# Sharing image 1's statistics between three engines, and a reordered turn, in a fused group-norm and gating kernel

**Trace summary.** The page is one execution under the profiler, slowest core; times in us unless marked ns, Lnnn a source line. Parts: engine busy times, 40 slices in busy tenths (PEclk is TensorE's granted clock), DMA queues, the critical chain, the costliest instruction groups (busy, mean ns, idle before and its releaser), DMA issues.

```text
span 228.1 us, 2857 instructions; the slowest of 8 cores (223.5 to 228.1 us)
## 1 busy us (share of the span) xinstructions
PE 171.8 (75%) x1060; PEld 89.9 (39%) x1060; DVE 187.8 (82%) x250; ACT 105.5 (46%) x78; POOL 82.7 (36%) x99
## 2 busy tenths in 40 slices
PE   0666556652978989698989899389799999999720
PEld 0333223331535445355555454125444443544200
DVE  0487778877487999999999999974999999999940
ACT  2000000000014755554545463533799999999770
POOL 0000000000012844443535352350587778777700
PEclk9999999998599999999999999956999999999995
DMA  6999999999999949998999999404457777887788
GB/s 211 292 306 335 338 333 351 341 333 328 348 330 333 363 196 289 368 323 302 336 352 274 352 254 381 198 19 167 185 247 302 323 329 303 342 335 309 299 365 164
DMA packets 10237, 67.61 MB, mean 296 GB/s; under 512 B 1264, under 2 KB 1264, under 8 KB 2544
## 3 DMA queue, kind: packets, MB, share of 16 engines
q1 hardware_dynamic: 9936, 67.11, 83.6%
q10 hardware_dynamic: 288, 0.32, 0.6%
HBM read 33.88 MB, written 33.55 MB: 296 GB/s over the span
## 4 chain that ended last, share of the span: by engine, by line
DVE 32%; DMA 24%; PE 16%; issue 12%; ACT 11%; POOL 2%; SPq 0%; ACTq 0%; DVEq 0%
DMA ring<-x 24%; DVE bn L423 14%; DVE ring L518 7%; PE ps_s L621 6%; DVE ring L513 5%; ACT dcomp L370 5%; PE ps_w L634 5%; DVE maskb L497 4%; ACT ring L383 4%; PE ps_w L569 2%; POOL dcomp L322 1%; PE ps_h L607 1%; PE ps_f L584 1%; POOL small L316 1%; ACT dcomp L375 1%
## 5 line engine op out<-in xcount | busy, mean ns | idle before, releaser
L423 DVE BATCH_NORM_STATS2 bn<-ring 128x6 f32<-128x512 f32 x128 | 80.2, 691 | 18.7 <-DMA ring<-x 18.7
L322 POOL TENSOR_TENSOR dcomp<-dcomp,maskb 128x512 f32<-128x512 f32 x62 | 70.6, 1160 | 60.3 <-DVE maskb L497 60.3
L634 PE MATMUL ps_w<-dcomp,wout 64*128 64x512 f32 x256 | 71.5, 629 | 10.0 <-DVE ring L513 5.5
L383 ACT ACTIVATE ring<-ring,small 128x2048 f32<-128x2048 f32 x30 | 60.1, 2004 | 37.3 <-DVE ring L513 24.7
L518 DVE SCALAR_TENSOR_TENSOR ring<-ring,small,ps_w 128x1024 f32<-128x1024 f32 x43 | 54.5, 1276 | 6.3 <-PE ps_w L634 6.1
L569 PE MATMUL ps_w<-ring,par 128*64 128x256 f32 x256 | 35.5, 425 | 27.4 <-DMA ring<-x 20.5
L370 ACT ACTIVATE dcomp<-ps_s,par 128x1024 f32<-128x1024 f32 x31 | 37.0, 1195 | 7.7 <-PE ps_s L621 7.7
L621 PE MATMUL ps_s<-gates,wide 64*128 64x256 f32 x256 | 36.0, 397 | 2.9 <-ACT gates L363 0.7
L634 PEld LDWEIGHTS ps_w<-dcomp,wout 64*128 64x128 f32 x256 | 24.2, 190 | 31.4 <-POOL dcomp L322 18.2
L569 PEld LDWEIGHTS ps_w<-ring,par 128*64 128x64 f32 x256 | 18.6, 150 | 43.0 <-DMA ring<-x 27.2
L621 PEld LDWEIGHTS ps_s<-gates,wide 64*128 64x128 f32 x256 | 25.7, 190 | 23.0 <-issue 19.7
(11 more groups left out here) (44 smaller groups left out, 29.7 us busy)
## 6 DMA issues: line engine op xcount, KB each, us to landing
ring<-x SPq DMA_DIRECT2D x30, 1024.0 KB, 12.7
out<-ring SPq DMA_DIRECT2D x30, 1024.0 KB, 4.3
ring<-x SPq DMA_DIRECT2D x4, 512.0 KB, 13.0
out<-ring SPq DMA_DIRECT2D x3, 512.0 KB, 5.7
out<-ring SPq DMA_DIRECT2D x2, 256.0 KB, 6.4
par<-packed ACTq DMA_DIRECT2D x1, 283.5 KB, 10.5
par<-packed ACTq DMA_DIRECT2D x1, 32.0 KB, 6.1
```

The lines of the kernel that those rows point to most:

```text
L322: nc.gpsimd.tensor_tensor(d, d, maskb[:, g % MASKS, n], ALU.mult).then_inc(compared, 1)
L383: nc.scalar.activation(chunk(g), chunk(g), ACT.Identity, bias=bias).then_inc(out_ready, 1)
L423: last = nc.vector.bn_stats(bn[:, row:row + 2].rearrange("p r m -> p (r m)"), ring[:, g % RING, n, k].rearrange("p (r f) -> p f r", r=EVEN))
L634: last = nc.tensor.matmul(ps_w[:, n, k], wout[rows, b], dcomp[rows, g % COPIES, n], start=True, stop=True)
```

**Starting point.**

| | before |
|---|---|
| median of three runs | 228.3 us |
| profiled execution: time / span | 229.88 us / 228.1 us |
| VectorE busy | 187.8 us (82%) |
| TensorE matmul busy | 171.8 us (75%) |
| ScalarE busy | 105.5 us (46%) |
| GpSimd busy | 82.7 us (36%) |
| DMA | 67.61 MB, mean 296 GB/s |

**Reference program.**

```python
xn = group_norm(x, 32 groups of 2 channels, eps=1e-5)
zt = sigmoid(W2 @ relu(W1 @ mean(xn, T) + b1) + b2)
zf = sigmoid(W2 @ relu(W1 @ mean(xn, F) + b1) + b2)
s = einsum('bctf,oc->botf', zf[..., None] * zt[:, :, None, :], wf) + bf
dcomp = where(s > THRESHOLDS[23], s, 0.0)
out = x + (einsum('bktf,ck->bctf', dcomp, wf2) + bf2) * xn
```

**Modification.** In image 1, piece 0 of each chunk keeps `bn_stats`. For piece 1, ScalarE squares the two blocks with an accumulated output, and the row sums are taken by VectorE with a reduction: for chunks 1 to 14 of pair sums that GpSimd has made (1,024 elements to 512), for chunks 0 and 15 of the data itself. VectorE clears the squares' column once and rescales the row sums ahead of the total, and the total waits for the squares. Each iteration's folds trail a little more, and the last three are made in iteration 12 ahead of the group sums. In iteration 13 the second gain comes ahead of the excitation, the spread of rstd behind `spread_s`, and the output weights ahead of the comparison.

```diff
-FOLDS = [1, 2, 3, 2, 3, 3, 3, 3, 3, 3, 3, 2]
+FOLDS = [1, 2, 2, 3, 2, 3, 2, 3, 2, 3, 2, 3]
+LAST_FOLDS = PIECES * CH - FIRST_FOLDS - sum(FOLDS)
+PAIRED = range(1, CH - 1)
+PAIR_BUFS = 2
...
+            def pair_up(c):
+                wait_loaded(pool, CH + c)
+                at = c - PAIRED.start
+                if at >= PAIR_BUFS:
+                    pool.wait_ge(rows_done, PIECES * (CH + c - PAIR_BUFS + 1))
+                xs = ring[:, (CH + c) % RING, 1].rearrange("p k (e f) -> p (k e) f", e=EVEN)
+                nc.gpsimd.tensor_tensor(pair_of(at), xs[:, :, 0:F // 2], xs[:, :, F // 2:],
+                                        ALU.add).then_inc(paired, 1)
...
                 if g + 3 < B * CH and g + 3 != CH + 1:
                     widen(g + 3)
+                for c in second_pieces(units_at(g - 1)):
+                    if c in PAIRED:
+                        pair_up(c)
...
+            def squares_of(c):
+                wait_loaded(act, CH + c, [1])
+                act.wait_ge(cleared, 1)
+                for k in range(BLOCKS):
+                    row = k * QT + c * ROWS + EVEN
+                    if c or k:
+                        act.wait_ge(squared, BLOCKS * c + k)
+                    nc.scalar.activation(ps_h[:, :], ring[:, (CH + c) % RING, 1, k], ACT.Square,
+                                         accum_out=bn[:, row, 2:3]).then_inc(squared, 1)
...
                 if g + 2 < B * CH:
                     copy_s(g + 2)
+                for c in second_pieces(units_at(g)):
+                    squares_of(c)
                 add_mean(g)
...
+                if g >= CH and n:
+                    sums_of(i)
+                    return
+                if g == CH:
                     dve.wait_ge(zin_done, 1)
+                    nc.vector.memset(rows_of(1, 2), 0.0).then_inc(cleared, 1)
...
+            def sums_of(c):
+                if c in PAIRED:
+                    at = c - PAIRED.start
+                    dve.wait_ge(paired, at + 1)
+                    xs = pair_of(at).rearrange("p (k e) f -> p k e f", k=BLOCKS)
+                else:
+                    xs = ring[:, (CH + c) % RING, 1].rearrange("p k (e f) -> p k e f", e=EVEN)
+                nc.vector.tensor_reduce(rows, xs, AX.X, ALU.add).then_inc(rows_done, 1)
...
             def total(b):
                 dve.wait_ge(rows_done, PIECES * CH * (b + 1))
+                if b:
+                    nc.vector.tensor_scalar(rows_of(1, 1), rows_of(1, 1), 1.0 / F, None, ALU.mult).then_inc(rescaled, 1)
+                    dve.wait_ge(rescaled, 1)
+                    dve.wait_ge(squared, BLOCKS * CH)
...
                 scale(g, 1)
+                if g == TURN + 2:
+                    out_weights(1)
                 if g + 2 < B * CH:
                     compare(g + 2)
...
                 gain(g, 0)
                 if g == TURN + 2:
+                    gain(g, 1)
                     excite(1)
                 if g + 2 < B * CH:
                     spread_s(g + 2)
+                if g == TURN + 2:
+                    spread_rstd(1)
+                    continue
                 if g == TURN + 1:
+                    for _ in range(LAST_FOLDS):
+                        fold(1, folds)
+                        folds += 1
                     group_sums(1)
                 gain(g, 1)
```

More of the change, by code:

```diff
@@ L72, with second_pieces @@
 FIRST_FOLDS = 1
-FOLDS = [1, 2, 3, 2, 3, 3, 3, 3, 3, 3, 3, 2]
-assert FIRST_UNITS + sum(UNITS) == FIRST_FOLDS + sum(FOLDS) == PIECES * CH
+FOLDS = [1, 2, 2, 3, 2, 3, 2, 3, 2, 3, 2, 3]
+LAST_FOLDS = PIECES * CH - FIRST_FOLDS - sum(FOLDS)
+assert FIRST_UNITS + sum(UNITS) == PIECES * CH and LAST_FOLDS == 3
 JOINED = range(1, TURN)
+PAIRED = range(1, CH - 1)
+PAIR_BUFS = 2
+def second_pieces(units):
+    return [u // PIECES for u in units if u % PIECES]
 LAGGED = 3
@@ L138, in build @@
         maskb = sb("maskb", [P, MASKS, PIECES, BANK], BF16)
-        bn = sb("bn", [P, NROWS, 3])
+        bn = sb("bn", [P, NROWS, 3])[:, :, :]
         gates = sb("gates", [P, B, F + T])
@@ L143, in build @@
         wout = sb("wout", [P, B, P])
+        pair = sb("pair", [P, F + T])
         w1s = sb("w1s", [P, (HALVES + 1) * OC])
@@ L169, in build @@
         square = ps_h[:, F:F + NROWS]
+        square_1 = ps_h[:, F:F + NROWS // PIECES].rearrange("p (k i e) -> p k i e", k=BLOCKS, i=CH)
         group = ps_h[:, 0:2 * 3].rearrange("p (l m) -> p l m", l=2)
@@ L185, in build @@
         rows_done = sem("rows_done")
+        cleared = sem("cleared")
+        paired = sem("paired")
+        squared = sem("squared")
+        rescaled = sem("rescaled")
         folded = sem("folded")
@@ L217, in build, with rows_of, pair_of, units_at @@
         END = B * CH - 1
+        def rows_of(n, field):
+            return bn.rearrange("p (k i n e) m -> p n k i e m", k=BLOCKS, i=CH, n=PIECES)[:, n, :, :, :, field]
+        def pair_of(at):
+            return (pair[:, :] if at % PAIR_BUFS else gates[:, 1]).rearrange("p (r f) -> p r f", r=BLOCKS * EVEN)
+        def units_at(g):
+            done = FIRST_UNITS + sum(UNITS[:g])
+            return range(done, done + UNITS[g]) if g < len(UNITS) else []
         def u_of(b, rows=slice(0, P)):
@@ L355, in mean_squares @@
                     act.wait_ge(stat_done, 2 * b)
-                nc.scalar.activation(square, bn[:, :, 1], ACT.Square, scale=float(np.sqrt(F)),
+                    act.wait_ge(squared, BLOCKS * CH)
+                rows = rows_of(0, 1) if b else bn[:, :, 1]
+                nc.scalar.activation(square_1 if b else square, rows, ACT.Square, scale=float(np.sqrt(F)),
                                      accum_out=stat[:, b, 2:3]).then_inc(stat_done, 1)
@@ L404, in _ @@
             copy_s(1)
+            for c in second_pieces(range(FIRST_UNITS)):
+                squares_of(c)
             for g in range(B * CH):
@@ L417, in stats @@
                 wait_loaded(dve, g, [n])
-                if g == CH and n == 0:
+                i = g % CH
+                if g >= CH and n:
+                    sums_of(i)
+                    return
+                if g == CH:
                     dve.wait_ge(zin_done, 1)
-                i = g % CH
+                    nc.vector.memset(rows_of(1, 2), 0.0).then_inc(cleared, 1)
                 for k in range(BLOCKS):
@@ L425, in stats @@
                 last.then_inc(rows_done, 1)
+            def sums_of(c):
+                rows = bn.rearrange("p (k i n e) m -> p i n k e m", k=BLOCKS, i=CH, n=PIECES)[:, c, 1, :, :, 1]
+                if c in PAIRED:
[5 more added lines that the diff above has]
+                nc.vector.tensor_reduce(rows, xs, AX.X, ALU.add).then_inc(rows_done, 1)
             def total(b):
                 dve.wait_ge(rows_done, PIECES * CH * (b + 1))
+                if b:
+                    nc.vector.tensor_scalar(rows_of(1, 1), rows_of(1, 1), 1.0 / F, None, ALU.mult).then_inc(rescaled, 1)
+                    dve.wait_ge(rescaled, 1)
+                    dve.wait_ge(squared, BLOCKS * CH)
                 nc.vector.tensor_reduce(stat[:, b, 0:2], bn[:, :, 1:3].rearrange("p r m -> p m r"),
@@ L558, in _ @@
                     relu(1)
-                if g == TURN + 2:
-                    out_weights(1)
         @block.tensor
@@ L671, in _ @@
                     squeeze(1)
-                if g == TURN + 2:
-                    spread_rstd(1)
                 if g < len(FOLDS):
```

**Estimate beforehand.** The prediction took TensorE, at 11.1 us of 12 a pair, to bind, with ScalarE close and the DMA engines binding as well. Its sum was 228.3 - 4.5 (iterations) + 2 - 2 (turn) = 223.8 us, range 220 to 228.5.

**After the run.** The edit saved 2.7% of the run time.

The changed kernel takes 222.01 us, the median of four runs (220.75 to 223.04), against 227.84 us before: ratio 0.9728, 95% interval 0.969 to 0.9766. Once more on the chip that ran one of the experiments it took 222.07 us against 228.49 us: 0.9755, interval 0.9708 to 0.9803. The profiled execution took 223.04 us; its slowest core, core 6, has a span of 221.2 us. In some executions the cores of one die show a lower clock and the time is longer, so medians and ratios in the experiments leave those executions out; a ratio is an estimate from all the others and not the quotient of two medians.

A forecast was written before the change was run, and what follows sets the result against it.

The forecast's parts named there:

- TensorE then binds; 0.4 us an iteration, 4.5 us over eleven: Iterations 1 to 11: VectorE falls to 9.8 us of 12 a pair, TensorE's 11.1 binds; saves 4.5 us in all.
- The DMA engines bind as well: Iterations 1 to 11: two iterations need 4.2 MB, and the DMA engines moved 308 GB/s while full.
- A reduction at the 490 ns of the existing one: VectorE, iterations 1 to 11: one 512-element reduction at 490 ns replaces two 691 ns statistics instructions for half the half-chunks.
- ScalarE: 4.5 us more a pair: Iterations 1 to 11: two squares at 0.7 us plus accumulator reading of 0.19 us; ScalarE goes from 6.42 to 10.9 us.
- At the turn 2 us more for the squares and the mean addition: Turn: ScalarE's four squares (3.5 us) and 2 us mean addition, VectorE's full reduction and rescale, add about 2 us.
- The folds and the gain give back about 2 us at the turn: Turn: three folds fill TensorE's idle time, holding its clock up; with the gain ahead of the excitation, about 2 us back.

**Why the prediction was right in sign and size, and which steps it missed.**

**Forecast and outcome.** The prediction was 223.8 us (220 to 228.5), faster with a chance of 0.66. Measured: 222.0 us, 2.7% faster, and 222.1 us when repeated.

**The main cause.** Two things that need each other make the kernel faster. The sharing shortens the iterations that carry image 1's statistics from 6.0 to 5.61 us, and the three folds that were moved behind them take TensorE out of its wait for late loads and let it keep its clock on half of the cores in the turn (5 and 4 of 8, against none). Alone, each side gives 0.8%: 226.1 against 228.0 us with the sharing and the old turn and fold list, 226.2 us with the new ones and the old statistics. Both together give 2.4 to 2.7%. With the sharing and the new order, but the folds back where they were, the kernel took 224.6 us (ratio 0.987); with the sharing and the late folds, but the old order in iteration 13, it took 222.5 us, against 222.1 us for the whole change. In the time the order of iteration 13 can't be told from nothing (ratios 0.9756 and 0.9755); in the traces it is worth 1.3 to 1.6 us of the part from the group sums of image 1 to the end.

**"TensorE then binds; 0.4 us an iteration, 4.5 us over eleven": the number came, the reason did not hold.** The iteration went from 12.0 us a pair to 11.22 us, 0.39 us each. From the first joined scale (one instruction for both pieces of a chunk, first in iteration 1) to the group sums of image 1, cores that wait for no load went from 67.33 to 63.18 us, so 4.15 us, with another 0.4 us ahead of that scale. But TensorE's busy time was not the limit. The 11.1 us a pair were read from iterations with six folds a pair, and the change's own list of folds has five: TensorE is busy for 10.3 us a pair after. With the old list of folds beside the sharing it was busy for 11.1 us, and the pace was the same 11.22 us. What sets it is two other things in turn. In the iterations with three pieces of statistics VectorE is still full, at 5.95 or 5.60 us where it needed 6.56. In those with two, the scale (2.3 us) and then gain, spread and gain (2.8 us) wait for each other in a loop of 5.44 us, which is just what these iterations took before, so there the relief of VectorE gave nothing. That this comes to the 0.4 us which the forecast drew from TensorE is luck.

**"The DMA engines bind as well": only at the end, and the sum carried no term for it.** The numbers given with it would not fit either: 4.2 MB at 308 GB/s are 13.6 us, more than the 12.0 us that two iterations took before. With half of image 0's stores left out, all eight cores took 63.16 to 63.20 us from the first joined scale to the group sums, so everything above in the changed kernel is late loads: on average 1.7 us in one trace and 0.4 us in the other. The intervals between joined scales are the same on every core of the changed kernel with the DMA engines at 0.94 to 1.05 from 90 to 130 us, so a full DMA share alone was no limit; the loads of the last chunks were. The waits of core 6 show who stood for them, from 75 to 160 us (us in total, times, longest):

```profile
ACT ps_h L404 <- DMA ring<-x: 5.7, 3, 3.8
...
DVE bn L489 <- DMA ring<-x: 2.5, 1, 2.5
```

**"A reduction at the 490 ns of the existing one": mis-read, without effect.** That row reads 256 elements, not 512. The new reductions take 675 ns for 512 and 1,214 ns for 1,024. The Trainium skill (VectorE: DVE Perf Modes, the perf-mode tier table) has `tensor_reduce` at its lowest rate for every type; the trace agrees, with 539 ns for 512 elements more, 1.05 ns each. It did not matter since VectorE has slack in two of four iterations.

**"ScalarE: 4.5 us more a pair": near.** A square took 598 + 188 ns, so 2.5 x 1.57 = 3.9 us. ScalarE was the limit in no iteration: with half of the stores left out and so all loads in time, it was busy for 10.6 and 10.7 of 12 us, and the pace was unchanged.

**"At the turn 2 us more for the squares and the mean addition": half of it or less.** ScalarE of core 4 after, start, duration, and idle time before:

```profile
137.53 0.60 ACT L404 ACTIVATE ps_h<-ring 128x512 f32<-128x512 f32 x1 [3.36 <-DMA ring<-x]
...
138.28 0.60 ACT L404 ACTIVATE ps_h<-ring 128x512 f32<-128x512 f32 x1
138.82 0.19 ACT L404 ACTIVATION_READ_ACCUMULATOR ps_h<-ring 128x1 f32 x1
138.91 1.99 ACT L440 ACTIVATE ring<-ring,small 128x2048 f32<-128x2048 f32 x1
140.80 0.26 ACT L413 ACTIVATE ps_h<-bn 128x64 f32<-128x64 f32 x1
```

The chain is there as forecast: late load, squares, mean addition, last statistics step, then the group sums at 141.25 us. But part of it passes while VectorE still reduces. On core 6 VectorE's total was done at 143.77 us and the group sums began at 144.71, so the chain costs 0.9 us, not 2; where no load came late the group sums began 0.05 us after VectorE's total, and it costs nothing.

**"The folds and the gain give back about 2 us at the turn": the mis-sized term.** From the group sums of image 1 to the end the kernel went from 79.9 to 76.1 us (76.3 repeated), 3.5 to 3.8 us, where the sum gave back 2. With the sharing in place, that part took 80.6 us with neither the late folds nor the new order, 77.7 us with either alone, and 76.1 to 76.3 us with both. So either is worth 2.9 us by itself and 1.3 to 1.6 us behind the other, together about twice what was forecast for them; the stretch read for it, 6 us at a clock of 0.50, did not show how long the low clock would cost. The matmuls ahead of the group sums do hold the clock up: with three idle folds added to the kernel whose real folds were back in place, it stayed at 1.00 on all eight cores, without them on none, and this part took 75.7 against 77.7 us. That is not all the clock, as the idle folds also made the part begin up to 2.0 us after its inputs were ready. Between cores of the changed kernel, those that kept the clock were 0.9 us faster in one trace and 1.2 us in the other (means of 75.8 against 76.7 us, and 75.7 against 77.0 us). The Trainium skill (TensorE: Matmul & The Clock Gate, What's actually happening) says that the clock has a throttled default of half rate which activity releases; the granted clock agrees in so far as more matmuls ahead of the group sums kept it on more cores, 0, 5 and 4, or 8 of 8. The length of the idle time there does not order the cores: one kept the clock behind 2.0 us, and one lost it behind 0.1 us.

**What the sum lacked altogether** is that folds which run ahead of their loads hold up the gains behind them once the iterations are faster. With the early folds the last interval of joined scales rose from 5.44 us to 6.3 us on average with the sharing alone, 6.9 us with only the folds put back and up to 11.0 us on one core; with the late folds it was 5.43 to 5.45 us on every core of five traces. How much of this reaches the time is not shown: from the first joined scale to the group sums, the kernels with the sharing took 64.8 and 65.3 us with early folds and 63.6 to 64.9 us with late ones, and the changed kernel's own two traces are 1.3 us apart there.

**What stays open.** How the 2.6 us between 224.6 and 222.0 us divide between clock and held-up gains: the idle folds reached 223.5 us, with a delay of their own of 1.4 us on average. Why the two halves together give some 1% more than their product is only partly traced: the sharing lengthens the part from the group sums to the end by 0.7 us with the old turn (79.9 to 80.6) and shortens it by 0.7 to 0.9 us with the new one (77.0 to 76.1 and 76.3). Why of two cores with the same work one keeps its clock and one loses it was not found. And a limit of the largest kind, each core's own wait for its last loads, differs between runs of one kernel (64.85 and 63.59 us), more than some of the differences looked for.

**What to carry to other kernels.**

When one engine of a full pipeline is relieved, the next limit need not be the next fullest engine: here it was in half of the iterations a loop of 5.44 us through two engines, with 0.63 us to spare on the one that was relieved. Look also for the next wait in the streams in program order: work that only needs to be done by a later point (here folds of data just loaded) should stand behind the work that others wait for, or a faster pace turns it into a block. The same moved work can fill the idle time ahead of a serial section, which then runs at TensorE's full clock on more of the cores; count that section's matmuls at both clocks when predicting. Test the parts of a change together as well as alone: here each alone was worth 0.8% and both 2.4% or more.

**What the runs showed of the hardware.**

**GpSimd's operations hold up some of VectorE's.** The mask comparison (float32 in, one tensor), of core 3 before and then after, as shortest, median and longest of 31:

```profile
L497 DVE TENSOR_SCALAR maskb<-dcomp,par x31: 742/748/757, 71.4 to 214.2; 128x1024 bf16<-128x1024 f32 x31
```

```profile
L577 DVE TENSOR_SCALAR maskb<-dcomp,par x31: 740/753/1305, 71.8 to 203.2; 128x1024 bf16<-128x1024 f32 x31
```

On that core a comparison began at 96.93 us and took 1.01 us while a pair sum of GpSimd ran from 96.12 to 97.39 us. The second step of the output weights took 1.08 us in the old order, where GpSimd's first product of an iteration runs beside it (the two from 151.00 us took 2.27 us, so the first ended about 152.1 us, the step at 152.24), and 0.28 us in the new one. The Trainium skill (SBUF — State Buffer, SBUF: two separate sides) calls the port pair that VectorE and GpSimd share an exclusive lock, held for the whole instruction; the durations agree with it, the step having ended 0.1 us after the product.

**GpSimd's pair sums took longer than its products of the same size:** 1,282 ns in the median against a mean of 1,158 ns, for 128 x 512 elements. A pair sum reads two parts of one float32 tensor, a product one float32 and one bfloat16 tensor; which of this matters was not tried.

**The clock in the turn is a matter of each core.** In each of two executions of the changed kernel four or five of eight cores kept it and the others fell to 0.50 for 3.4 or 6.8 us; the part from the group sums to the end was 75.3 to 76.3 us on those that kept it and 76.5 to 77.4 us on the others. In the repeated execution it fell on two cores on which TensorE had waited 0.1 us ahead of the group sums and then once, 1.3 us, and stayed up on another with the same waits.
